# Block scores in the layout of a threshold search, scalar operands in its steps, and other work as filler between its counts

## The edit

Block scores: one matmul for each of eight query blocks of a segment and each half of the heads writes them with head and segment on the partitions, so that PSUM holds the search's layout; the search reads them there, ScalarE keeps a scaled copy in SBUF, and the DRAM tensor goes. The maxima of own tokens and the block values (formerly ahead of the search) become the first two fillers. Small search operations take scalar (pointer) operands instead of tensors, and the multiply of T stands between a count and the use of its total. GpSimd makes its constants earlier and starts its splits only after the normalised scores; the rows of `ka` are loaded by DMA rather than copied by VectorE; three input loads move from ScalarE's queue to SyncE's; the first head's mask loads are split between two queues, half of them behind the barrier.

```diff
@@ sync
                 for k in range(KCH):
                     sp.dma_start(xt[:, k], t["xt"][k]).then_inc(xt_in[k], 16)
+                sp.dma_start(search[:], t["search"]).then_inc(search_in, 16)
+                sp.dma_start(wv[:], t["wv"]).then_inc(wv_in, 16)
+                sp.dma_start(bv_all[:], t["bv"].to_broadcast([P, D])).then_inc(wv_in, 16)
...
-                sp.wait_ge(lows_copied, 1)
-                for par in range(2):
-                    sp.dma_start(scr["low"].rearrange("(g two) q k -> two q g k", two=2)[par],
-                                 lows[par * NBLK:(par + 1) * NBLK]).then_inc(low_stored, 16)
-                sp.wait_ge(low_stored, 16 * 2)
-                sp.dma_start(low[:], scr["low"].rearrange("n (s q) k -> (n s) (q k)", s=SEG)).then_inc(low_in, 16)
+                sp.wait_ge(cst_ready, 6)
+                for slot in range(2):
+                    for at in (0, P // 2):
+                        sp.dma_start(ka[at + 2 * HD:at + 3 * HD, slot], onehot[:]).then_inc(block_rows_in, 16)
...
-                for c in range(QCH):
-                    load_masks(sp, qa, em, 0, c, mask_at[0][c])
+                load_masks(sp, qa, em, 0, 0, range(0, KCH // 2), mask_at[0][0])
+                sp.wait_ge(block_rows_in, 16 * 4)
@@ gpsimd
+                pool.wait_ge(norm_ready, 1)
                 for n, (which, cc, oh) in enumerate(UNITS):
@@ scalar
+                    if n == BEFORE_SEARCH // HALVES - 1:
+
+                        act.wait_ge(rm_ready, 1)
+                        nc.scalar.activation(rm_wide[:], rm[:].unsqueeze(2).to_broadcast([P, NBLK // SEG, BLK]), ACT.Copy).then_inc(rm_widened, 1)
+                        act.wait_ge(norm_ready, 1)
+                        nc.scalar.activation(low[:], ps_m[:, 1], ACT.Copy, scale=SCALE).then_inc(low_copied, 1)
...
+                act.wait_ge(expanded, 1)
+                load_masks(act, qa, em, 0, 0, range(KCH // 2, KCH), mask_at[0][0])
@@ vector
-                    last = nc.vector.tensor_tensor(qbd[:, oh], means[:, 0, oh].unsqueeze(1).to_broadcast([P, HPH, NBLK]),
-                                                   small[:, c0:c0 + HPH].unsqueeze(2).to_broadcast([P, HPH, NBLK]), ALU.mult)
+                    last = nc.vector.tensor_tensor(qbd[:, oh].rearrange("p q h s -> p h s q"),
+                                                   means[:, 0, oh].rearrange("p (s q) -> p s q", s=SEG).unsqueeze(1).to_broadcast([P, HPH, SEG, NBLK // SEG]),
+                                                   small[:, c0:c0 + HPH].unsqueeze(2).unsqueeze(3).to_broadcast([P, HPH, SEG, NBLK // SEG]), ALU.mult)
...
-                dve.wait_ge(low_in, 16)
-                low3 = low[:].rearrange("n (q k) -> n q k", k=NBLK)
+                dve.wait_ge(lows_ready, 1)
+                low3 = ps_m[:, 1].rearrange("n (q k) -> n q k", k=NBLK)
...
-                nc.vector.reduce_max(rm[:], low3, AX_X).then_inc(rm_ready, 1)
+                step(nc.vector.reduce_max(rm[:], low3, AX_X))
+                nc.vector.tensor_scalar(rm[:], rm[:], SCALE, None, ALU.mult).then_inc(rm_ready, 1)
...
                 for i, e in enumerate(EXPONENTS):
                     count(V)
+                    if i:
+                        step(nc.vector.tensor_scalar(T, T, F, None, ALU.mult))
...
-                    step(nc.vector.tensor_tensor(T, T, F, ALU.mult))
-
-
-                step(nc.vector.tensor_tensor(U, T, SG, ALU.mult))
...
                     if j < MANTISSA:
-                        step(nc.vector.scalar_tensor_tensor(VM, U, -(2.0 ** -(j + 1)), V, ALU.mult, ALU.add))
+                        step(nc.vector.tensor_scalar(VM, U, -(2.0 ** -(j + 1)), V, ALU.mult, ALU.add))
                         step(nc.vector.tensor_scalar(C, total(), ENOUGH, U, ALU.is_ge, ALU.mult))
-                        step(nc.vector.scalar_tensor_tensor(V, C, 2.0 ** -j, VM, ALU.mult, ALU.add))
+                        step(nc.vector.tensor_scalar(V, C, 2.0 ** -j, VM, ALU.mult, ALU.add))
@@ tensor
-                for g in range(HEADS // 2):
-                    oh, i = divmod(2 * g, HPH)
-                    last = nc.tensor.matmul(ps_m[:, 1, g * NBLK:(g + 1) * NBLK], qbd[:, oh, i:i + 2].rearrange("p h q -> p (h q)"),
-                                            means[:, 1, oh], start=True, stop=True)
+                for q in range(NBLK // SEG):
+                    for oh in range(HALVES):
+                        last = nc.tensor.matmul(ps_m[oh * NBLK:(oh + 1) * NBLK, 1, q * NBLK:(q + 1) * NBLK],
+                                                qbd[:, oh, q].rearrange("p h s -> p (h s)"), means[:, 1, oh], start=True, stop=True)
...
+                pe.wait_ge(low_copied, 1)
                 for n in range(COUNTS):
                     pe.wait_ge(counted, n + 1)
                     nc.tensor.matmul(ps_m[:, 1, n:n + 1], same, cnt[:, 0:1], start=True, stop=True).then_inc(totalled, 1)
...
+                    filler(n)
...
+                for n in range(COUNTS, HALO_AT + 1 + KT):
+                    filler(n)
                 halo_scores()
@@ attend, sync
+                load_masks(sp, qa, em, 0, 1, range(KCH), mask_at[0][1])
                 sp.wait_ge(expanded, 2)
```

More of the change, by code:

```diff
@@ L76, in load_operands, with load_masks @@
         sp.dma_start(ka[at + row:at + row + HD, h % 2], scr["k"][part, feats]).then_inc(landed, 16)
-def load_masks(sp, qa, em, h, c, landed):
-    for kc in range(KCH):
+def load_masks(sp, qa, em, h, c, chunks, landed):
+    for kc in chunks:
         at = c * P // 2 + kc * HD
@@ L102, in prepare @@
         search = sb("search", [P, S_ALL])
-        own = sb("own", [P, OWN_T])
         bias_qk = sb("bias_qk", [P, 2, HALVES])
@@ L107, in prepare @@
         means = sb("means", [P, 2, HALVES, NBLK])
-        qbd = sb("qbd", [P, HALVES, HPH, NBLK])
+        qbd = sb("qbd", [P, HALVES, NBLK // SEG, HPH, SEG])
         onehot = sb("onehot", [HD, SEQ], F16)
-        lows = sb("lows", [P, HEADS // 2, NBLK])
-        rows_max = sb("rows_max", [P, HEADS])
+        rm_wide = sb("rm_wide", [P, NBLK // SEG, BLK])
         full_k = sb("full_k", [P, HALVES, SEQ])
@@ L135, in prepare @@
         xq_in = [sem(f"xq_in{k}") for k in range(QCH)]
[L136 to L140, removed]
+        bias_ready, blocks_summed = (sem(n) for n in ("bias_ready", "blocks_summed"))
+        means_ready, means_copied, qbd_ready, lows_ready, norm_ready = (
+            sem(n) for n in ("means_ready", "means_copied", "qbd_ready", "lows_ready", "norm_ready"))
+        rm_widened, low_copied, vlow_ready, vlow_copied, rmx_ready, rmx_copied = (
+            sem(n) for n in ("rm_widened", "low_copied", "vlow_ready", "vlow_copied", "rmx_ready", "rmx_copied"))
         qk_ready, x_ready = sem("qk_ready"), sem("x_ready")
@@ L145, in prepare @@
         bias_scaled, v_ready, v_packed, v_biased = (sem(n) for n in ("bias_scaled", "v_ready", "v_packed", "v_biased"))
-        low_stored, low_in, sel = sem("low_stored"), sem("low_in"), sem("sel")
+        sel, block_rows_in = sem("sel"), sem("block_rows_in")
         counted, totalled = sem("counted"), sem("totalled")
@@ L161, in prepare @@
         TIES = COUNTS
-        V_AT = NU * HALVES - BEFORE_SEARCH + 1
         own_max_at = ps_v[:, 0, 0:QT * HEADS]
@@ L204, in _ @@
                 sp.wait_ge(expanded, 1)
-                for c in range(QCH):
-                    load_masks(sp, qa, em, 0, c, mask_at[0][c])
+                load_masks(sp, qa, em, 0, 0, range(0, KCH // 2), mask_at[0][0])
+                sp.wait_ge(block_rows_in, 16 * 4)
             @block.gpsimd
             def _(pool):
-                nc.gpsimd.memset(rows_max[:], 0.0).then_inc(rows_set, 1)
                 nc.gpsimd.memset(v[:], 0.0).then_inc(v_pad, 1)
-                pool.wait_ge(small_in, 16)
-                nc.gpsimd.tensor_copy(own[:].rearrange("p (b t) -> p b t", t=BLK),
-                                      small[:, C_OWN:C_OWN + OWN_B].unsqueeze(2).to_broadcast([P, OWN_B, BLK])).then_inc(own_ready, 1)
+                nc.gpsimd.memset(ident[:], 0.0).then_inc(cst_ready, 1)
+                nc.gpsimd.memset(identity[:], 0.0).then_inc(cst_ready, 1)
+                nc.gpsimd.memset(onehot[:], 0.0).then_inc(cst_ready, 1)
                 pool.wait_ge(v_pad, 1)
@@ L223, in _ @@
                 pool.wait_ge(v_pad, 4)
-                nc.gpsimd.memset(ident[:], 0.0).then_inc(cst_ready, 1)
-                nc.gpsimd.memset(identity[:], 0.0).then_inc(cst_ready, 1)
-                nc.gpsimd.memset(onehot[:], 0.0).then_inc(cst_ready, 1)
                 pool.wait_ge(cst_ready, 3)
@@ L266, in _ @@
                 act.dma_start(small[:], t["small"]).then_inc(small_in, 16)
-                act.dma_start(search[:], t["search"]).then_inc(search_in, 16)
-                act.dma_start(wv[:], t["wv"]).then_inc(wv_in, 16)
-                act.dma_start(bv_all[:], t["bv"].to_broadcast([P, D])).then_inc(wv_in, 16)
                 act.wait_ge(w_in, 16 * 3)
@@ L310, in _ @@
```

(86 more changed lines are left out.)

## What the kernel has to compute

```python
low = einsum('bnd,bmd->bnm', Qh, Kh) * SCALE        # scores of block means, 64 x 64 for each of 16 heads
row_max = low.max(-1, keepdims=True)
norm = low - row_max
norm = norm + band * 5000.0                         # blocks next to the diagonal always count
top_vals, idx = top_k(norm.reshape(Bm, n * n), 256) # 256 block pairs for each head
thresh = top_vals[:, -1]
hi_mask = norm >= thresh
...                                                 # exact softmax over the chosen pairs (hi_out, hi_norm)
low_attn = exp(low - row_max - 10000.0 * hi_mask) * BLK
low_out = einsum('bnm,bmd->bnd', low_attn, Vh)      # all other pairs by their block means
...                                                 # the two parts are joined; layer norm; experts; layer norm
```

## Where the time went without the edit

| what | value |
|---|---|
| time, median of 3 runs (lowest to highest) | 647.27 us (644.72 to 649.82) |
| the profiled execution's own time | 647.11 us |
| its span on the slowest core (all cores) | 645.3 us (632.9 to 645.3) |
| busy TensorE / VectorE / ScalarE / GpSimd | 563.4 / 500.9 / 400.7 / 166.4 us |
| mean granted TensorE clock of that core | 0.928 |

### Profiler output for the unedited kernel

The page is one execution under the profiler, slowest core; times in us unless marked ns, Lnnn a source line. Parts: engine busy times, 40 slices in busy tenths (PEclk is TensorE's granted clock), DMA queues, the critical chain, the costliest instruction groups (busy, mean ns, idle before and its releaser), DMA issues. The chain is left out here.

```text
span 645.3 us, 12241 instructions; the slowest of 8 cores (632.9 to 645.3 us)
## 1 busy us (share of the span) xinstructions
PE 563.4 (87%) x4563; PEld 221.4 (34%) x4563; DVE 500.9 (78%) x842; ACT 400.7 (62%) x777; POOL 166.4 (26%) x226
## 2 busy tenths in 40 slices
PE   2677774789999998999999999999977799899993
PEld 1432442112222332232323322233224356455652
DVE  2568876898999986999999999996116886876555
ACT  0223220018888976899899998997876689443222
POOL 5523200721012201201122011110102676522221
PEclk9877897558999998999999999999997899999998
DMA  8131490022244946563344524322013000001000
GB/s 221 60 98 67 100 113 32 11 47 48 52 80 65 200 114 136 93 111 59 72 71 83 83 56 80 64 46 41 10 27 138 2 1 1 1 2 34 0 1 33
DMA packets 32944, 41.17 MB, mean 64 GB/s; under 512 B 9715, under 2 KB 23413, under 8 KB 32758
## 3 DMA queue, kind: packets, MB, share of 16 engines
q1 hardware_dynamic: 31878, 39.01, 30.1%
q10 hardware_dynamic: 1008, 1.39, 0.9%
HBM read 31.32 MB, written 4.85 MB: 56 GB/s over the span
## 5 line engine op out<-in xcount | busy, mean ns | idle before, releaser
L879 DVE TENSOR_REDUCE mx<-s 128x1 f32<-128x1024 f32 x256 | 297.3, 1217 | 20.2 <-PE s L1001 18.4
L857 ACT ACTIVATE pt<-s 128x512 f32<-128x512 f32 x512 | 272.2, 600 | 39.5 <-PE s L1017 36.8
L1001 PE MATMUL s<-ka,qa 64*128 64x512 f16 x512 | 171.0, 410 | 10.4 <-DVE sums L872 6.1
L1017 PE MATMUL s<-qa,ka 64*128 64x512 f16 x512 | 162.5, 388 | 6.9 <-issue 6.0
L1043 PE MATMUL acc<-pt,v 128*32 128x256 f32 x2048 | 165.6, 396 | 0.8
L1043 PEld LDWEIGHTS acc<-pt,v 128*32 128x32 f32 x2048 | 41.0, 108 | 100.8 <-ACT pt L857 59.7
L1017 PEld LDWEIGHTS s<-qa,ka 64*128 64x128 f16 x512 | 36.5, 93 | 113.6 <-ACT pt L857 80.3
L786 POOL TENSOR_TENSOR mb<-mfull,down 128x8 f16<-128x8 f32 x16 | 3.2, 203 | 216.7 <-DVE mfull L883 216.7
L1336 ACT ACTIVATE sg<-gu 128x512 f32<-128x512 f32 x32 | 19.1, 597 | 60.2 <-PE gu L1619 59.0
L1273 POOL TENSOR_TENSOR h_lo<-hh,h_hi 128x512 f16<-128x512 f32 x32 | 37.1, 1162 | 71.4 <-ACT h_hi L1324 71.3
L1492 DVE TENSOR_TENSOR hh<-sg,gu 128x512 f32<-128x512 f32 x32 | 21.9, 684 | 37.5 <-issue 32.8
(11 more groups left out here) (270 smaller groups left out, 624.8 us busy)
## 6 DMA issues: line engine op xcount, KB each, us to landing
qa<-s_q SPq DMA_DIRECT2D x96, 128.0 KB, 3.9
ka<-s_k SPq DMA_DIRECT2D x96, 64.0 KB, 4.1
qa<-em SPq DMA_DIRECT2D x256, 16.0 KB, 1.8
gu_w<-in_xt SPq DMA_DIRECT2D x4, 512.0 KB, 9.6
s_k<-parts SPq DMA_DIRECT2D x8, 256.0 KB, 3.0
gu_w<-in_gate SPq DMA_DIRECT2D x1, 1920.0 KB, 9.6
gu_w<-in_up SPq DMA_DIRECT2D x1, 1920.0 KB, 11.0
down_w<-in_down SPq DMA_DIRECT2D x1, 1920.0 KB, 8.1
```

Of the source, the lines that this page charges most:

```text
L857: nc.scalar.activation(pt[:, tile % PTS], s2[:, entry % RINGS], ACT.Exp, scale=1.0 / SCORE_UNIT).then_inc(s2_free, 1)
L879: nc.vector.reduce_max(mx[:, h % TINY, tq, half:half + 1], s1[:, entry % 2].rearrange("p a k -> p (a k)"), AX_X).then_inc(s1_free, 1)
L1001: mm = nc.tensor.matmul(s1[:, entry % 2, w % 2], qa[0:ROWS, h % 2, kc, tq * P:(tq + 1) * P], ka[0:ROWS, h % 2, kc * CHUNK:(kc + 1) * CHUNK ...
L1017: nc.tensor.matmul(s2[:, entry % RINGS], ka[ROWS:P, h % 2, k * P:(k + 1) * P], qa[ROWS:P, h % 2, k // 4, c * CHUNK:(c + 1) * CHUNK], start ...
```

## Forecast, written ahead of the run

VectorE's chain up to the first score product was taken to bound the later stages. Gains of 6.9 + 4 + 1.5 + 2.4, near 14.8 us, of which 13.5 were kept, gave 634 us, range 627 to 641.

## Timing with the edit

The edit saved 2.5% of the run time.

| | before | after |
|---|---|---|
| time, median | 647.32 us (644.72 to 649.82, 4 runs) | 628.89 us (627.01 to 630.54, 4 runs) |
| ratio, 95% interval | | 0.9748 (0.9711 to 0.9785) |
| the profiled execution's own time / span of its slowest core | 647.11 / 645.3 us | 630.54 / 628.7 us |
| spans of the eight cores | 632.9 to 645.3 us | 617.2 to 628.7 us |

The kernel became 18.4 us faster. This is the line of busy times on the page of after, for its slowest core.

The account below looks back on a forecast made before the run.

Parts of the forecast that it names:

- The trip through DRAM: Ahead of the search: scores reduced in PSUM at once instead of coming back from DRAM, about 6.9 us less.
- GpSimd beside the two products: Block-diagonal query products (6.37 us) contend with GpSimd's selections and splits; splits wait, constants come earlier: about 4 us less.
- the broadcast operands: Strongest contrary way, in part: block-diagonal products stay slow by their broadcast operands; 649 us in all, chance of slower 0.03.
- the twice as many, half as wide score matmuls: Block-score matmuls on TensorE ahead of the search, in the new layout: counted as even, no gain or loss.
- The search: Threshold search of 33 counting rounds: one multiply leaves the path, one operation grows; net about 1.5 us less.
- a multiply that moves into a wait: Search, line 410, 8 times, mean 349 ns: moves into the wait for TensorE, 2.8 us less.
- an operation that takes a pointer operand: Search, line 419, 22 times: grows from 159 to about 218 ns, 1.3 us more.
- The end: Last count to barrier: mask loads take off 4.6 us, late value tiles add 2.2 us; together 2.4 us less.
- the two value tiles: Two value tiles of 1.11 us move behind the last count, ahead of the mask's transposition: 2.2 us more.
- The cut from 14.8 to 13.5 us: Allowance on the summed gain, since TensorE's fillers may hold some search rounds back: 13.5 us kept of 14.8.

## Looking back

### Why the prediction was right, and where a term was mis-sized

The prediction was 634 us, range 627 to 641, from a sum of 14.8 us of which 13.5 were kept; the kernel takes 628.89 us, 18.4 us less than before (ratio 0.9748; on a second chip 0.9741, some 16.7 us). The direction and most of the mechanisms were right, but the sum was too small, and one of its terms came out near its size by luck.

**The main cause.** The chain of VectorE ahead of the first score product became shorter by 15.2 us in the mean of eight cores (second stage from 109.0 to 93.7 us) and by 19.2 us on the slowest profiled one (113.75 to 94.56 us). What stands behind it gave back 0.9 us in the mean and 2.7 us on that core. The largest part is the trip of the block scores through DRAM: with it alone put back into the changed kernel, the time was 636.15 us, 0.9868 of the kernel before instead of 0.974 to 0.975, and all eight cores needed 6.1 us more up to the first count and, in the mean, 2.1 us more in the search. Next come the mask loads ahead of the barrier (with all eight put back, 633.17 us and a second stage that begins 6.0 instead of 2.5 us after the expanded mask) and the small steps (put back, 631.51 us and 3.1 us more of search). By time alone neither of these two is apart from noise, as the intervals overlap with that of the changed kernel; that they cost what they do is shown by the traces of all cores.

**The trip through DRAM, forecast at 6.9 us.** The size was right: 7.13 us lay between the scaling and the reduction before, and with the trip alone put back the first count came 6.1 us later. But in the kernel before, VectorE did 4.4 us of other work during the trip (row maxima, casts, copies of the block rows into `ka`) and was idle for only 1.99 us of it at the end. The trip's 6.9 us could be gained only because the change takes this work off VectorE as well; with the work left in its place, about 2 us would have been left on that core; this is an estimate from the idle time, and no run tried it. A second effect was not foreseen: behind the trip's idle time TensorE's granted clock is 0.50, and the first filler then takes 3.57 instead of 1.94 us ahead of a total.

**GpSimd beside the two products, forecast at 4 us.** The mechanism was right and the size was near on the slowest core: 6.37 to 1.92 us. That contention is the cause, and not the broadcast operands, is shown by the kernel before with GpSimd's work moved alone: the same products took 1.29 us on every core. But only two of eight cores paid it in full in the profiled execution and two in part, and that run gave 0.4% (0.9958, interval 0.9928 to 0.9989), since another core is then the slowest. The prediction read one core.
The Trainium skill (SBUF — State Buffer, section "Who interferes with whom") says that a VectorE instruction with two SBUF inputs contends with a GpSimd instruction that reads SBUF, and that the second one to issue waits until the first is done. The traces agree for single instructions: in the changed kernel with the old small steps put back, a two-tensor operation on one element per partition took 1.04 us when it began inside a split, ended with it, and took 0.16 us elsewhere. In the kernel before the wait was longer than that: on core 0 the first product began at 20.65 us inside one of GpSimd's selections, and ended at 26.42 us, behind three splits that followed the selection without a gap (22.51 to 25.87 us), though all three began after the product.

**The step that failed: "the twice as many, half as wide score matmuls I count as even".** They took 3.67 us before and 1.15 after on the slowest core, 2.5 us less; in the mean of the cores 2.83 and 1.15. In the kernel before with GpSimd held back and nothing else, the old shape took 2.00 us: 1.7 us of the gain are the clock (granted 0.50 after 5.65 us of idle time before, 1.00 with the products on time), and 0.85 us the new shape. The new layout as a whole is indeed nearly even, as the products that write it take 1.92 us where the old ones took 1.29 with GpSimd out of the way, 0.63 us more. What the prediction left out is the clock: it gave these matmuls no term for the lower level at which they had run.

**The search, forecast at 1.5 us less.** Too small: it became 3.3 us shorter in the mean, 2.7 us on core 0. The forecast had 2.8 us less in the eight exponent rounds, for a multiply that moves into a wait, and 1.3 us more in the mantissa rounds, for an operation that takes a pointer operand. In the means the exponent rounds became 3.2 us shorter (17.7 to 14.5 us), and the mantissa rounds stayed as they were (38.7 to 38.8 us). The operation grew from 159 to 214 ns on core 0, as forecast (218). But on three other cores its old form took 192 to 219 ns in the mean, as some of them were held up, and VectorE's waits for the totals of these rounds fell from 6.2 to 5.3 us in the mean. A further 0.7 us on core 0 went between the final threshold and the finished mask, where one subtraction over 512 elements was dropped.

**The end, forecast at 4.6 us less and 2.2 us more.** On core 0, 2.4 us were forecast and 2.7 found: 4.3 us less to the barrier, 1.6 us more to the turned mask. The first part was right; the second is near by luck. The prediction took the two value tiles at the price of their work at the higher clock. At that clock they cost nothing: on core 7, where they ran at 1.00 and took 1.97 us beside VectorE's last steps, threshold to mask took 5.9 us, which is the 6.6 us of before less the dropped subtraction. On the other seven cores the granted clock fell to 0.50 behind 2.08 us of idle time, and the stretch took 7.5 to 7.6 us. What was paid there is the clock.
The Trainium skill (Trainium Kernel Development and Optimization, section "Key Constraints") says that issuing transfers from several engines saves only the sequencer's issue time. Issue time is what the barrier waits for here, and the traces agree: the second stage began 0.69 to 0.71 us after the last issue ahead of it, whether one queue issued eight loads (5.74 and 4.95 us) or two queues two each, with the other four behind the barrier (1.45 us). The split between queues and the move behind the barrier were not tried apart.

**The cut from 14.8 to 13.5 us** for fillers that hold rounds back was not needed: on core 0 VectorE's waits for the totals went from 2.8 to 2.1 us in the exponent rounds and from 6.1 to 5.6 us in the mantissa rounds. What the reordered input loads do was not in the sum: the products start 0.7 us later on core 0 and 1.2 us in the mean, and 0.2 to 1.0 us later in the means of the other runs with this order. The loads were not tried alone.

### What to carry to other kernels

Look at the stretch on every core before pricing it: a contention that hits two of eight sets the time of all, and its removal is worth only the distance to the next slowest. A short run of matmuls behind a wait is priced with its granted clock, on every core: whoever shortens the wait may give the clock back too, and work moved behind a wait may lose it. Before pricing a transfer that is to go, look at what the engine does while it waits for it, as that work is on the chain next. Issue time on a queue is work on the critical path when a barrier stands behind it.

### What the runs showed of the hardware that was not expected

- A cast of 256 elements of VectorE (a single input) was held up like the two-input forms: 1.22 instead of 0.27 us while GpSimd's splits ran. The counts (746 ns, 33 times, before and after) and the small operations with a pointer operand (214 ns in the mean of 22, with splits among them) were not.
- A pointer operand costs VectorE about 55 ns on one element per partition (214 against 159 ns), but no operation with one took more than 221 ns in the search's rounds, while the tensor form put back took 159 to 264 ns in the means of single cores and 1.16 us in one instance. On average the two are near even for this operation (214 and 204 ns).
- Which of the two engines loses depends on who is running when the other arrives, and differs between cores of one execution: 1.62 us for the products on core 1, 6.04 us on core 6.
- The same idle time of TensorE did not always have the same effect on its clock: behind 2.08 us after the final threshold, the granted clock fell to 0.50 on seven of eight cores of the changed kernel, in both of its profiled executions, and stayed at 1.00 on the eighth. What decides it is not shown.
